# Layer 1's exponentials also written to PSUM, and read there by the multiply of the primary slots

## The diff under test

`ps_prob` is a view of the PSUM bank of `ps_xs`, which layer 1 doesn't use. ScalarE computes the exponentials of a tile twice, to `prob` in SBUF and then to `ps_prob`; the multiply of the primary slots waits for the second and reads it. The sum of the exponentials and PE's product with `prob` still read SBUF.

```diff
+        ps_prob = ps_xs[:, 0:2 * H * SLOTS].rearrange("p (b h s) -> p b h s", b=2, h=H)
...
         T = {n: sem("second_" + n) for n in ("end_copied map_ready mapT_ready mapT_copied spread_ready back_ready e_ready "
-                                             "prob_ready pf_ready weighted y_ready low_ready exp_ready "
+                                             "prob_ready prob_spread pf_ready weighted y_ready low_ready exp_ready "
...
                 def softmax2(t, half, b):
                     act.wait_ge(T["e_ready"], t + 1)
                     act.activation(prob[:, b, :, :], e[:, :, :], ACT.Exp).then_inc(T["prob_ready"], 1)
+                    act.activation(ps_prob[:, b, :, :], e[:, :, :], ACT.Exp).then_inc(T["prob_spread"], 1)
...
                 def weigh2(t, half, b):
-                    dve.wait_ge(T["prob_ready"], t + 1)
+                    dve.wait_ge(T["prob_spread"], t + 1)
                     by_head = keys[:, b, 0:PRIMARY, 0:D].rearrange("p s (h k) -> p s h k", h=H)
                     nc.vector.tensor_tensor(
                         by_head, by_head,
-                        prob[:, b, :, 0:PRIMARY].rearrange("p h (s a) -> p s h a", a=1).to_broadcast([P, PRIMARY, H, HD]),
+                        ps_prob[:, b, :, 0:PRIMARY].rearrange("p h (s a) -> p s h a", a=1).to_broadcast([P, PRIMARY, H, HD]),
                         ALU.mult)
```

## The program it belongs to

```python
def _L0_gnn_ref(qs, ks, HpGraph_e_k):
    scores = jnp.einsum('nd,md->nm', qs, ks)
    scores = jax.nn.leaky_relu(scores, negative_slope=LEAKY_SLOPE)
    scores = jnp.where(HpGraph_e_k > 0, scores, NEG_BIG)
    return jnp.einsum('nm,md->nd', jax.nn.softmax(scores, axis=1), ks)

def _L1_gnn_ref(h, adj, W, a):          # 4 heads of 32
    Wh = (h @ W).reshape(N, H, D)
    s_src = jnp.einsum('nhd,hd->nh', Wh, a[0, :, :D])
    s_dst = jnp.einsum('nhd,hd->nh', Wh, a[0, :, D:])
    e = s_src[:, None, :] + s_dst[None, :, :]
    e = jnp.where(e >= 0, e, ALPHA * e)
    e = jnp.where(adj[:, :, None] > 0, e, NEG_INF)
    h_prime = jnp.einsum('ijh,jhd->ihd', jax.nn.softmax(e, axis=1), Wh)
    return jax.nn.elu(h_prime.reshape(N, H * D))

x = _layernorm(x + _L0_gnn_ref(x, L0_gnn_ks, adj), axis=-1)
x = _layernorm(x + _L1_gnn_ref(x, adj, L1_gnn_W, L1_gnn_a), axis=-1)
```

## Baseline

| what | us |
|---|---|
| time, median of 3 runs (lowest to highest) | 3128.08 (3125.29 to 3129.53) |
| the profiled execution, by its span | 3126.0 |
| first and last start of the gathers of L524 | 1580.3 and 3099.7 |
| GpSimd busy | 2270.7 (73%) |
| VectorE busy | 1755.8 (56%) |
| PE busy | 1649.0 (53%) |
| ScalarE busy | 1051.7 (34%) |

### Its profile

The page is one execution under the profiler, slowest core; times in us unless marked ns, Lnnn a source line. Parts: engine busy times, 40 slices in busy tenths (PEclk is TensorE's granted clock), DMA queues, the critical chain, the costliest instruction groups (busy, mean ns, idle before and its releaser), DMA issues.

```text
span 3126.0 us, 38546 instructions
## 1 busy us (share of the span) xinstructions
PE 1649.0 (53%) x9026; PEld 1395.6 (45%) x9026; DVE 1755.8 (56%) x9832; ACT 1051.7 (34%) x2369; POOL 2270.7 (73%) x2313
## 2 busy tenths in 40 slices
PE   3757667667657667667524444434434444343444
PEld 1545545455546446545524333433433343343343
DVE  3777778778778778778533344334334434433443
ACT  3566566566566566566300000000000000000000
POOL 2777777777777777777557777777777777777775
PEclk8877888878787878878656666666666666666666
DMA  8766666666666666665112222222222222222221
GB/s 314 255 231 228 254 218 229 254 216 229 255 215 232 250 216 229 255 215 189 45 42 53 54 55 52 54 54 54 54 54 54 54 54 54 54 54 54 55 54 39
DMA packets 113110, 436.30 MB, mean 140 GB/s; under 512 B 41008, under 2 KB 57648, under 8 KB 96560
## 3 DMA queue, kind: packets, MB, share of 16 engines
q1 hardware_dynamic: 39216, 281.36, 23.1%
q0 software_dynamic: 73728, 153.50, 20.4%
HBM read 426.18 MB, written 8.52 MB: 139 GB/s over the span
## 4 chain that ended last, share of the span: by engine, by line
POOL 33%; DVE 27%; issue 21%; PE 14%; DMA 3%; DVEq 1%; ACT 1%; POOLq 0%; SPq 0%; ACTq 0%
POOL keys L524 32%; DVE prod L879 5%; PE ps_y L1213 5%; DVE cand L746 3%; DVE found L756 2%; PE ps_code L1141 2%; DVE cols L754 2%; DVE cand L756 2%; DVE codes L754 2%; PE ps_spill L1181 1%; PE ps_score L1167 1%; DVE prod L892 1%; DMA adj_sb<-in_adj_dram 1%; DMA keys<-wh_rows,idx 1%; POOL keys L496 1%
## 5 line engine op out<-in xcount | busy, mean ns | idle before, releaser
L524 POOL DMA_INDIRECT keys<-wh_rows,idx x1152 | 1169.6, 1015 | 385.5 <-issue 344.3
L496 POOL DMA_INDIRECT keys<-in_L_gnn_ks_dram,idx x960 | 917.2, 955 | 379.7 <-issue 274.0
L1213 PE MATMUL ps_y<-keys,ident 128*128 128x128 f32 x1920 | 370.1, 380 | 328.4 <-DVE keys L1074 328.4
L1213 PEld LDWEIGHTS ps_y<-keys,ident 128*128 128x128 f32 x1920 | 358.1, 292 | 344.1 <-DVE keys L1074 178.7
L542 ACT ACTIVATE hit<-adj_sb 128x8192 bf16<-128x8192 int32 x64 | 449.3, 7020 | 44.8 <-DMA adj_sb<-in_adj_dram 44.8
L1032 DVE TENSOR_TENSOR spread<-slot_hot,keys 128x100 f32<-128x100 f32 x192 | 39.2, 260 | 703.2 <-DMA keys<-wh_rows,idx 703.2
L1167 PE MATMUL ps_score<-spread,to_row 128*128 128x25 f32 (+1 forms) x768 | 158.9, 360 | 461.9 <-DVE spread L1032 423.7
L1167 PEld LDWEIGHTS ps_score<-spread,to_row 128*128 128x128 f32 x768 | 136.6, 262 | 507.8 <-DVE spread L1032 439.0
L1213 PEld LDWEIGHTS ps_y<-weighed,ident 128*128 128x128 f32 x1920 | 323.6, 266 | 8.9 <-ACT weighed L600 8.9
L1213 PE MATMUL ps_y<-weighed,ident 128*128 128x128 f32 x1920 | 323.2, 347 | 8.0 <-ACT weighed L600 8.0
L595 ACT ACTIVATE weighed<-keys,prob 128x128 f32<-128x128 f32 x960 | 293.1, 391 | 3.5
(11 more groups left out here) (139 smaller groups left out, 3019.2 us busy)
## 6 DMA issues: line engine op xcount, KB each, us to landing
adj_sb<-in_adj_dram SPq DMA_DIRECT2D x128, 2048.0 KB
keys<-in_L_gnn_ks_dram,idx POOLq DMA_INDIRECT x1152, 2.6
keys<-wh_rows,idx POOLq DMA_INDIRECT x1152
wh_rows<-wh_sb SPq DMA_DIRECT2D x64, 66.0 KB
out_dram<-x SPq DMA_DIRECT2D x64, 64.0 KB, 1.5
weighed<-in_L_gnn_a_dram SPq DMA_DIRECT2D x1, 128.0 KB, 5.0
w_ext<-in_L_gnn_W_dram SPq DMA_DIRECT2D x1, 64.0 KB, 1.8
x_sb<-in_x_dram SPq DMA_DIRECT2D x1, 0.5 KB, 21.2
```

Of the source, the lines that this page charges most:

```text
L496: pool.indirect_dma_start(out=keys[:, b, s, 0:D], out_offset=None, in_=ks, in_offset=bass.IndirectOffsetOnAxis(ap=idx[:, b, s:s + 1], axis ...
L524: pool.indirect_dma_start(out=keys[:, b, s, :], out_offset=None, in_=wh_dram, in_offset=bass.IndirectOffsetOnAxis(ap=idx[:, b, s:s + 1], a ...
L1213: mm(ps_y[:, 0:D], ident[:, :], rows[:, s, 0:D], start=(s == 0), stop=False)
```

## On the chip

Change in run time: -2.4%.

With the change the kernel takes 3056.36 us (median of 4 runs, 3052.23 to 3058.44), against 3128.81 us before (median of 4). The ratio is 0.976, 95% interval 0.9748 to 0.9772: 72 us less.

The account below looks back on a forecast made before the run. The prediction took GpSimd's row gathers to bound layer 1. From 3128.81 us before, 62 x 1.07 = 66 us saved, less a few us given back, led to 3064 us, range 3048 to 3086.

Parts of the forecast that it names:

- What bounds the layer: Layer 1, first gather to last: GpSimd's 1152 row gathers of L524 bound it, so delaying one delays the end.
- Whether PSUM lifts the hold: Multiply of L1057 in layer 1: with one operand in PSUM, its gather takes 0.94 us instead of 2.01 us.
- The size of the hold: Gathers under layer 1's multiply: about 1.07 us lost per tile, about 62 multiplies, 66 us saved.
- What is left, and what is given back: Later short operations meet layer 1's gathers at another phase: a few us given back, 0 to 20.
- the upper limit of the gain: Whole excess of layer 1's gathers over 0.94 us: 1152 x (1.015 - 0.94) = 86 us.
- The second exponential: ScalarE in layer 1: about 0.34 us more per tile, shifting the multiply equally, within slack except in the last tile.
- The feared slower end: Layer 1: PSUM doesn't lift the block, multiply 0.34 us later, 0.4 us more per tile, about 3153 us; slower 0.05.

## Afterwards

### Why the prediction was right, and which of its terms were off

**The main cause.** Layer 1 was paced by GpSimd, which issues 18 gathers per tile back to back. VectorE's 2.15 us multiply of the primary slots had both operands in SBUF, and held up the gather that started under it until it had ended. In the trace before, 63 gathers started under a multiply, one for each but the last, and every one of them ended 0.81 to 0.83 us after it. With one operand in PSUM that stops: 111 gathers started under the multiply and took 944 ns on average, the gathers' busy time fell by 72.9 us and the kernel's time by 72 us. This is shown, not only argued: with all of the change in place but that operand read from SBUF again, the kernel took 3133.44 us, and one more, unrelated multiply of the same size per tile, put into the changed kernel, added 88 us with its operands in SBUF and nothing with one of them in PSUM (3054.12 us against 3056.36).

The Trainium skill's page "SBUF — State Buffer", section "Who interferes with whom", states the rule: a VectorE instruction with two SBUF inputs contends with a GpSimd instruction that reads SBUF, and one with at most one SBUF input, outside of the 2-port modes, doesn't. By that rule these gathers, if they count as reading SBUF (their indices lie there), would be held before the change and not after it, and the trace agrees: 2.01 us under the multiply before, 0.94 us after.

**What bounds the layer.** The prediction took the gathers of layer 1 for the bound, so that a delay of one is a delay of the end. Right: time and gathers' busy time moved together in each run (72 and 72.9 us less with the change, 77 and 78.4 us more with the operand back in SBUF, 88 and 90.8 us more with the additional multiply in SBUF). The idle time ahead of the gathers stayed at 385 to 386 us.

**Whether PSUM lifts the hold.** The prediction read it from two short operations of layer 0, under one of which a gather took 1.07 us and under the other, with an operand in PSUM, 0.94 us. Right, and it carried over to an instruction nearly eight times as long (2.15 against 0.28 us).

**The size of the hold.** The prediction took 1.07 us per tile from one tile, for 62 tiles: 66 us. This term was too small: in the trace, the 63 gathers that started under a multiply took 74.6 us more than the median of 944 ns each, 1.18 us on average. How long a gather is held depends on where in the multiply it starts. The longest gather before started 0.06 us into a multiply and took 2916 ns, some 1.97 us over the median; the shortest of the held ones started 1.2 us into it and took 1764 ns. One tile is a sample of that, not its mean.

**What is left, and what is given back.** The prediction took the whole excess of the gathers over 0.94 us, 86 us, as the upper limit of the gain, which with 66 us for the multiply leaves 20 us to short operations; of the gain it expected a few us to be given back when these met the gathers at another phase. The 20 us were too much: the excess over the median gather was 1169.6 - 1152 x 0.944 = 82 us before, of which 74.6 lay under the multiply and 7.5 under other operations. After the change it is 1096.7 - 1152 x 0.944 = 9.2 us. So 1.7 us were given back, about as expected. The 8 us between 3064 and 3056 come mainly from the size of the hold, 74.6 and not 66 us.

**The second exponential.** The prediction gave it 0.34 us per tile, within slack. It takes 0.29 us and starts 0.24 us after the first one, and it isn't seen in the gathers' idle time. In the tile read, the multiply starts 7.13 us after the scores begin (L1034 at 2415.45, L1059 at 2422.58), against 6.83 us before; on average over the 64 tiles it is 6.97 against 6.85 us. So the multiply is shifted, but on average by 0.12 and not by 0.34 us. From the last gather's start to the end of the span the kernel now needs 27.6 us, before 26.3; what part of this 1.3 us is the exponential wasn't tried.

**The feared slower end.** A later multiply at a worse phase, with the hold not lifted, was put at 3153 us, 25 us over the kernel before. The changed kernel with the operand back in SBUF is that case: the phase was worse, but by 5.5 us in the gathers' busy time (1175.1 against 1169.6), and it took 3133.44 us.

### What to carry to other kernels

Where GpSimd issues indirect DMAs back to back and paces a stage, look in the timeline for issues that are longer than the median, and for the VectorE instruction that runs beside them: their excess over the median, summed, is the most that can be had (here 82 us, of which 73 came), and a better measure than one tile times the count. An operand in PSUM removes the hold, and a second write by an idle engine (here 0.29 us of ScalarE per tile) can be its price. Without room in PSUM, shorter instructions did most of it here: the same multiply in five pieces brought 55 us, the operand in PSUM 72.

### What the runs showed of the hardware

The hold of a gather by a VectorE multiply with both operands in SBUF is let go between two VectorE instructions even when they run back to back: with the multiply split into five pieces in a row of 2.43 us, no gather of the run took over 1364 ns. The Trainium skill's page "SBUF — State Buffer", section "Summary: rules for kernel authors", says that when a VectorE instruction with two SBUF inputs and a GpSimd instruction that reads SBUF meet, the second to issue is blocked until the first has finished. For the gathers the trace agrees, with holds that end with the instruction. A held gather ended 0.83 us after the multiply before the change, 0.82 us after it with the operand back in SBUF (2424.50 against 2423.68), and 0.81 us after the additional multiply in SBUF (2416.55 against 2415.74). As an undisturbed gather takes 0.94 us, all but some 0.12 us of it comes after the multiply, by this estimate.

A gather that started before the multiply isn't held by it: this one of the kernel before, from its timeline, was 0.28 us on its way when the multiply started at 2422.14, and took its normal time.

```profile
2421.86 0.94 POOL L524 DMA_INDIRECT keys<-wh_rows,idx  x1 [0.30 <-issue]
```

A lead of 0.01 us was enough. In the changed kernel with the operand back in SBUF, one gather started that much ahead of the multiply and took 0.94 us; in another tile it started 0.06 us after the multiply and took 2.91 us.

```profile
2254.48 0.94 POOL L525 DMA_INDIRECT keys<-wh_rows,idx  x1 [0.30 <-ACT idx L643]
2254.49 2.18 DVE L1059 TENSOR_TENSOR keys<-keys,prob 128x1920 f32<-128x1920 f32 x1
...
1897.00 2.15 DVE L1059 TENSOR_TENSOR keys<-keys,prob 128x1920 f32<-128x1920 f32 x1
...
1897.06 2.91 POOL L525 DMA_INDIRECT keys<-wh_rows,idx  x1 [0.30 <-issue]
```

In these traces, then, it is settled by which of the two starts first. The other way round the trace differs from the rule, and the measurement decides: a multiply behind a gather that started first took 2.18 us at most, against 2.15 us otherwise, and didn't wait for the gather's end.

The multiply itself was as fast from PSUM as from SBUF, 2.15 us each. Whether a gather is stopped where it reads its indices is open: no run here isolated it.
